# A linear-attention layer with a feed-forward branch: four tiles per weight slice at the start, and the context one tile further behind the scores

## What was changed

The ramp multiplies slices of v for tiles 0 and 1, then 2 and 3, then all four, and slices of the FFN likewise; TensorE multiplies zeros (into pS, which is overwritten later) before x is there. x tiles 2 and 3 are loaded after the first slices of Wv have landed, and tiles 4 and 5 only after the first slice of Wk. The bias load goes to GpSimd's queue, behind the FFN weights, and GpSimd clips the first four tiles. In the ramp's key and query chains the squares and head sums of the next tile are issued between the steps of the present one. After the ramp, context(t - 1) comes right behind scores(t), and the mix of a tile comes one attended tile later; the masked scores get two buffers, x three slots instead of four. At the end the mix of tile 30 stands between context(31) and mix(31).

```diff
-XS = 4
+XS = 3
...
+        def busy(n):
+            for _ in range(n):
+                pe.matmul(pS[:, :], sT[:, 0:128], sT[:, 0:512], start=True, stop=True)
...
-                        s0 = half * D + h01 * 512 + i * 128
+                        s0 = (t % 2) * 2 * D + half * D + h01 * 512 + i * 128
...
+        def attend(t):
+            scores(t)
+            if t > 0:
+                context(t - 1)
+
+        pe.wait_ge(zeros_done, 1)
+        busy(16)
         pe.wait_ge(ident_done, 1)
         turn_x(0)
+        busy(4)
         turn_x(1)
-        slices("v", Wv, (0, 1), value_slice)
-        for t in range(2, LEAD):
-            xnT_ready(t)
-            project("v", Wv, t, 0)
-            project("v", Wv, t, 1)
-        slices("y", Wf, (0, 1), ffn_slice)
+        busy(3)
+        slices("v", Wv, (0, 1), 0, 4, value_slice)
+        turn_x(2)
+        slices("v", Wv, (0, 1), 4, 6, value_slice)
+        turn_x(3)
+        slices("v", Wv, (2,), 0, 6, value_slice)
+        slices("v", Wv, (3,), 0, 6, value_slice)
+        slices("v", Wv, (0, 1, 2, 3), 6, 8, value_slice)
+        slices("y", Wf, (0, 1), 0, 3, ffn_slice)
+        slices("y", Wf, (2, 3), 0, 3, ffn_slice)
+        slices("y", Wf, (0, 1, 2, 3), 3, 8, ffn_slice)
+        slices("k", Wk, (0,), 0, 8, key_slice)
         first_betas()
-        for t in range(2, LEAD):
-            project("y", Wf, t, 0)
-            project("y", Wf, t, 1)
-        slices("k", Wk, (0,), key_slice)
...
-        for t in range(LEAD + 4, NTL):
-            beta_logits(t)
-            scores(t - 1)
+        for t in range(LEAD, NTL):
+            todo = scored(t, NTL)
+            beta_logits(t)
+            if t > LEAD:
+                attend(todo[0])
             project("k", Wk, t, 0)
             project("k", Wk, t, 1)
             project("q", Wq, t, 0)
-            context(t - 1)
             project("q", Wq, t, 1)
+            if t == LEAD:
+                scores(0)
             project("v", Wv, t, 0)
             project("v", Wv, t, 1)
+            if len(todo) == 2:
+                mix(todo[0] - 1)
+                attend(todo[1])
             if t == LAST:
                 break
             project("y", Wf, t, 0)
             project("y", Wf, t, 1)
-            mix(t - 1)
-        mix(LAST - 1)
-        scores(LAST)
+            if t > LEAD:
+                mix(todo[-1] - 1)
+        mix(LAST - 2)
+        attend(LAST)
         project("y", Wf, LAST, 0)
         project("y", Wf, LAST, 1)
         context(LAST)
+        mix(LAST - 1)
         mix(LAST)
...
-        for t in range(LEAD):
-            square(("k", t, 0), n)
-            square(("k", t, 1), n + 1)
-            n += 2
-            rk_of(t)
+        for t in range(LEAD):
+            if t + 1 < LEAD:
+                square(("k", t + 1, 0), n + 2)
+            rk_of(t)
+            if t + 1 < LEAD:
+                square(("k", t + 1, 1), n + 3)
+            n += 2
...
-        for t in range(LEAD):
-            head_sums(ssk, t, n, 0)
-            head_sums(ssk, t, n + 1, 1)
-            n += 2
-            guard(ssk, t, n, guard_k)
-            key_factor(t)
-            keys(t)
+        for t in range(LEAD):
+            n += 2
+            guard(ssk, t, n, guard_k)
+            if t + 1 < LEAD:
+                head_sums(ssk, t + 1, n, 0)
+            key_factor(t)
+            keys(t)
+            if t + 1 < LEAD:
+                head_sums(ssk, t + 1, n + 1, 1)
+            if t == 0:
+                stats(LEAD)
+            if t == 1:
+                shift(LEAD)
...
+        pool.dma_start(bias[:, :], fbi_hbm.broadcast_to([128, D])).then_inc(bias_landed, 16)
         for W, hbm, landed in ((Wk, wk_hbm, wk_landed), (Wq, wq_hbm, wq_landed)):
             for i in range(NT):
                 pool.dma_start(W[:, i * D:(i + 1) * D], hbm[i * 128:(i + 1) * 128, :]).then_inc(landed[i], 16)
+        for t in range(LEAD):
+            pool.wait_ge(frees["y_ev"], 2 * t + 2)
+            pool.tensor_scalar(slot(outt, t, OS), slot(outt, t, OS), CLIP, -CLIP,
+                               ALU.min, ALU.max).then_inc(first_clipped, 1)
...
-        for t in range(LEAD):
-            load(t)
+        load(0)
+        load(1)
+        sp.wait_ge(wv_landed[0], 16)
+        load(2)
+        sp.wait_ge(wv_landed[1], 16)
+        load(3)
+        sp.wait_ge(wk_landed[0], 16)
         sp.dma_start(bb[:, :], bb_hbm.broadcast_to([128, H])).then_inc(bb_landed, 16)
-        sp.wait_ge(wv_landed[NT - 1], 16)
         load(LEAD)
-        sp.dma_start(bias[:, :], fbi_hbm.broadcast_to([128, D])).then_inc(bias_landed, 16)
-        load(LEAD + 1)
-        turn_x(LEAD)
-        for t in range(LEAD):
-            turn_k(t)
-        turn_q(0)
-        turn_x(LEAD + 1)
-        for t in range(1, LEAD):
-            turn_q(t)
+        turn_k(0)
+        turn_k(1)
+        turn_x(LEAD)
+        turn_k(2)
+        load(LEAD + 1)
+        turn_k(3)
+        turn_q(0)
+        turn_q(1)
+        turn_q(2)
+        turn_q(3)
+        turn_x(LEAD + 1)
         load(LEAD + 2)
-        load(LEAD + 3)
...
-            for a in attended(t, NTL):
-                store(a)
+            if t > LEAD:
+                for a in scored(t, NTL):
+                    store(a - 1)
+        store(LAST - 1)
```

More of the change, by code:

```diff
@@ L29, with scored @@
 CS = 2
-def attended(t, ntl):
+def scored(t, ntl):
     if t < LEAD:
@@ L75, in bank_tables @@
         first("v", "v_ev", t)
-    for t in range(2):
+    for t in range(LEAD):
         first("y", "y_ev", t)
+    first("k", "kh_done", 0)
     add(("b", 0), 7, "z_done", 1)
-    for t in range(2, LEAD):
-        first("y", "y_ev", t)
-    for t in range(LEAD):
+    for t in range(1, LEAD):
         first("k", "kh_done", t)
@@ L91, in context @@
             turn(("c", t, half), "ctx_ev", 2 * t + half + 1)
+    def attend(t):
+        score(t)
+        if t > 0:
+            context(t - 1)
     for t in range(LEAD, ntl):
-        todo = attended(t, ntl)
+        todo = scored(t, ntl)
         turn(("b", t), "z_done", t - LEAD + 2)
+        if t > LEAD:
+            attend(todo[0])
+        pair("k", "kh_done", t)
+        pair("q", "qh_done", t)
         if t == LEAD:
-            pair("k", "kh_done", t)
-            pair("q", "qh_done", t)
             score(0)
-            pair("v", "v_ev", t)
-            context(0)
-            pair("y", "y_ev", t)
[L103 to L113, removed]
-            pair("y", "y_ev", t)
[L115 to L119, removed]
-            context(t - 1)
[L121 to L131, removed]
+        pair("v", "v_ev", t)
+        if len(todo) == 2:
+            pair("w", "w_add", todo[0] - 1)
+            attend(todo[1])
+        if t == ntl - 1:
+            pair("w", "w_add", t - 2)
+            attend(t)
+            pair("y", "y_ev", t)
+            context(t)
+            pair("w", "w_add", t - 1)
+            pair("w", "w_add", t)
+        else:
+            pair("y", "y_ev", t)
+            if t > LEAD:
+                pair("w", "w_add", todo[-1] - 1)
     return number, bank_of, before
@@ L173, in build_program @@
     vt = nc.alloc_sbuf_tensor("vt", [128, KS * D], BF16)
-    sT = nc.alloc_sbuf_tensor("sT", [128, 2 * D], BF16)
+    sT = nc.alloc_sbuf_tensor("sT", [128, 4 * D], BF16)
     ctxT = nc.alloc_sbuf_tensor("ctxT", [128, CS * D], BF16)
@@ L237, in build_program @@
     clipped = new_sem("clipped")
+    first_clipped = new_sem("first_clipped")
+    zeros_done = new_sem("zeros_done")
     x_in = new_sem("x_in")
@@ L285, in turn_x, with slices @@
             ins.then_inc(bank_full, 1)
[L287 to L291, removed]
+        def slices(kind, W, tiles, d0, d1, there):
+            for di in range(d0, d1):
+                there(di)
                 for t in tiles:
@@ L303, in slices @@
                             ins.then_inc(bank_full, 1)
+        def busy(n):
+            for _ in range(n):
+                pe.matmul(pS[:, :], sT[:, 0:128], sT[:, 0:512], start=True, stop=True)
         def value_slice(di):
-            if di >= 4 and di - 2 < LEAD:
-                turn_x(di - 2)
             pe.wait_ge(wv_landed[di], 16)
@@ L423, in pe_program @@
             project("k", Wk, t, 1)
-        slices("q", Wq, (0,), query_slice)
+        slices("q", Wq, (0,), 0, 8, query_slice)
         for t in range(1, LEAD):
@@ L427, in pe_program @@
             project("q", Wq, t, 1)
-        t = LEAD
-        beta_logits(t)
[L430 to L442, removed]
+        for t in range(LEAD, NTL):
+            todo = scored(t, NTL)
             beta_logits(t)
-            scores(a)
+            if t > LEAD:
+                attend(todo[0])
             project("k", Wk, t, 0)
@@ L447, in pe_program @@
             project("q", Wq, t, 0)
-            context(a)
             project("q", Wq, t, 1)
+            if t == LEAD:
+                scores(0)
             project("v", Wv, t, 0)
             project("v", Wv, t, 1)
[L452 to L457, removed]
```

(187 more changed lines are left out.)

## The program it belongs to

```python
xn = layernorm(x)                                    # x: 16 x 2048 x 1024, float32
q, k, v = xn @ Wq, xn @ Wk, xn @ Wv                  # 16 heads of 64
beta = sigmoid(xn @ Wb + bb)
q, k = l2norm(q), l2norm(k)                          # per head
scores = einsum('blhd,bthd->bhlt', q, k) * beta(t)   # no softmax
scores = scores * tril(ones(L, L))
attn = einsum('bhlt,bthe->blhe', scores, v) @ Wo
w = (weights >= 0) * 2 - 1                           # weights of the FFN, by sign only
y = clip((xn @ w.T) * scale + bias, -100, 100)
out = x + attn + y
```

## Where the time went without the edit

| | |
|---|---|
| time, median of 3 | 666.2 us (665.46 to 667.06) |
| profiled execution | 667.18 us, span of the slowest core 665.5 us |
| spans of the 8 cores | 660.0 to 665.5 us |
| TensorE matmul busy | 636.4 us (96%), 4832 instructions recorded |
| VectorE, ScalarE, GpSimd busy | 437.4 (66%), 272.0 (41%), 52.3 us (8%) |
| chain that ended last | TensorE 82%, DMA 8%, VectorE 4%, ScalarE 2%, GpSimd 2%, issue 2% |
| HBM | 55.12 MB read, 16.78 MB written |

### One profiled run, no edit

The page is one execution under the profiler, slowest core; times in us unless marked ns, Lnnn a source line. Parts: engine busy times, 40 slices in busy tenths (PEclk is TensorE's granted clock), DMA queues, the critical chain, the costliest instruction groups (busy, mean ns, idle before and its releaser), DMA issues.

```text
span 665.5 us, 14353 instructions; the slowest of 8 cores (660.0 to 665.5 us)
## 1 busy us (share of the span) xinstructions
PE 636.4 (96%) x4832; PEld 311.6 (47%) x4832; DVE 437.4 (66%) x820; ACT 272.0 (41%) x629; POOL 52.3 (8%) x79
## 2 busy tenths in 40 slices
PE   2969979999999999999999999999999999999997
PEld 1424434555555454555544445554545555454553
DVE  6167777667666766666677666667666666766565
ACT  3303333543444344444443444444444443444440
POOL 6050020001010000000000000000000000000000
PEclk9969998999999999999999999999999999999999
DMA  7999798486575555555655665556545665655534
GB/s 166 209 294 170 114 154 202 89 191 97 128 180 116 128 109 118 130 128 129 118 126 122 104 128 135 130 109 125 130 107 132 128 129 111 131 91 99 111 80 111
DMA packets 117382, 88.26 MB, mean 133 GB/s; under 512 B 99648, under 2 KB 99648, under 8 KB 117312
## 3 DMA queue, kind: packets, MB, share of 16 engines
q1 hardware_dynamic: 106800, 58.22, 37.7%
q0 software_dynamic: 10512, 29.14, 25.1%
HBM read 55.12 MB, written 16.78 MB: 108 GB/s over the span
## 4 chain that ended last, share of the span: by engine, by line
PE 82%; DMA 8%; DVE 4%; ACT 2%; POOL 2%; issue 2%; ACTq 0%; DVEq 0%; SPq 0%; POOLq 0%
PE pB L340 57%; PE pB L352 16%; DMA outt<-wfT 4%; DMA Wk<-wk 3%; PE pB L367 3%; PE pB L387 3%; PE pB L394 2%; PE pS L403 1%; DVE ssq L685 1%; DVE ssk L685 1%; DVE qh L698 1%; PE pB L332 1%; POOL Wv L895 1%; POOL Wk L905 1%; ACT sq L520 1%
## 5 line engine op out<-in xcount | busy, mean ns | idle before, releaser
L352 PE MATMUL pB<-Wo,ctxT 128*128 128x512 bf16 x512 | 115.7, 379 | 1.1 <-ACT ctxT L542 0.9
L340 PE MATMUL pB<-Wq,xnT 128*128 128x512 bf16 x488 | 114.7, 380 | 0.0
L340 PE MATMUL pB<-Wk,xnT 128*128 128x512 bf16 x488 | 110.3, 380 | 0.0
L340 PE MATMUL pB<-Wv,xnT 128*128 128x512 bf16 x472 | 109.0, 385 | 0.0
L340 PE MATMUL pB<-Wf,xnT 128*128 128x512 bf16 x472 | 106.7, 379 | 0.0
L520 ACT ACTIVATE sq<-pB 128x512 f32<-128x512 f32 x126 | 74.6, 597 | 60.1 <-PE pB L340 55.9
L731 DVE TENSOR_TENSOR sT<-pB,mask 128x512 bf16<-128x512 f32 x128 | 79.1, 679 | 0.8 <-PE pB L367 0.4
L352 PEld LDWEIGHTS pB<-Wo,ctxT 128*128 128x128 bf16 x512 | 49.8, 98 | 61.1 <-issue 1.6
L685 DVE TENSOR_REDUCE ssq<-sq 128x8 f32<-128x512 f32 x64 | 43.3, 684 | 46.7 <-ACT sq L520 46.7
L340 PEld LDWEIGHTS pB<-Wv,xnT 128*128 128x128 bf16 x472 | 46.7, 99 | 57.5 <-issue 3.4
L340 PEld LDWEIGHTS pB<-Wf,xnT 128*128 128x128 bf16 x472 | 45.7, 98 | 54.5
(11 more groups left out here) (84 smaller groups left out, 532.7 us busy)
## 6 DMA issues: line engine op xcount, KB each, us to landing
xf<-x SPq DMA_DIRECT2D x32, 512.0 KB, 4.4
outt<-x POOLq DMA_DIRECT2D x31, 512.0 KB, 6.0
out<-outt SPq DMA_DIRECT2D x31, 512.0 KB, 2.8
outt<-wfT POOLq DMA_DIRECT2D x8, 512.0 KB, 26.2
Wv<-wv POOLq DMA_DIRECT2D x8, 256.0 KB, 15.7
Wk<-wk POOLq DMA_DIRECT2D x8, 256.0 KB, 17.6
Wq<-wq POOLq DMA_DIRECT2D x8, 256.0 KB, 26.6
Wo<-wo POOLq DMA_DIRECT2D x8, 256.0 KB, 10.1
```

The lines of the kernel that those rows point to most:

```text
L340: ins = pe.matmul(b, slot(xnT, t, XTS, di * 128, di * 128 + 128), W[:, di * D + j * 512:di * D + j * 512 + 512], start=(di == 0), stop=(di ...
L352: ins = pe.matmul(b, slot(ctxT, t, CS, p * 128, p * 128 + 128), Wo[:, p * D + j * 512:p * D + j * 512 + 512], start=(p == 0), stop=(p == P ...
```

## Forecast, written ahead of the run

TensorE was taken to bound the steady part, Wk's load the ramp. Gains of 5, 3.4 and 2.6 us made 11; the end's 3 lost and 0.9 regained left 8.9, taken as 7.5: 658.7 us, range 653.5 to 664.0.

## On the chip

New time over old: 1.0156, so slower.

| | before | after |
|---|---|---|
| time, median of 4 | 666.63 us | 676.98 us |
| ratio | | 1.0156 (1.0136 to 1.0176) |
| profiled execution | 667.18 us | 676.86 us |
| spans of the 8 cores | 660.0 to 665.5 us, mean 662.7 | 671.1 to 675.0 us, mean 673.2 |
| last addition on VectorE, mean of the cores | 660.1 us | 665.9 us |

A forecast was written before the change was run, and what follows sets the result against it.

The forecast's parts named there:

- Wk 5 us sooner: Ramp: Wk's load lands 5 us earlier because the loads of tiles 4 and 5 come behind its first slice.
- the ramp's sum: Ramp: forecast gain of 11 us, from Wk's earlier load, the idle time taken back and the low clock taken back.
- The idle 3.4 us: TensorE's idle time between 90 and 100 us, to be taken back as key and query chains keep up: 3.4 us.
- the low clock, 2.6 us: Ramp: most of TensorE's low clock taken back; sixteen 512-column matmuls took 6.01 us where 2.4 GHz needs 3.4.
- The one warning at that place: Ramp: tile 5's transpose waits behind all four query transposes, so 7.5 us was taken instead of net 8.9.
- The end 3 us worse: End: the last store starts about 3 us later, behind tile 30's mix, x-add and store.
- The 0.9 us of waiting before the last mix: End: the context wait, now hidden behind tile 30's mix, gives back 0.9 us.
- The steady part was given nothing: From 300 to 450 us TensorE is busy throughout at full clock, so reordering scores, context and mix gains nothing.
- The strongest way to the other side: Wk no earlier, tile 5's transpose stalls TensorE at low clock, ramp gains nothing: 668.5 us; chance of slower 0.09.

## Review

### Why the prediction was wrong

**The cause of the loss.** The changed kernel takes 1.56% more than the one before, and this comes from two places. At the end, x is added to tile 30 by an accumulating DMA that can start only after that tile's mix, and the mix now stands right before the last one; the last tile's stores wait in the same in-order queue behind tile 30's. With x added to that tile by VectorE, and nothing else altered, the ratio fell from 1.0156 to 1.0063, and the time from the last addition to the end of the span from 7.3 to 2.6 us. At the start of the steady part, tile 6's x is loaded behind the query transposes and tile 5's statistics stand ahead of tile 4's keys, so that TensorE waits at the first scores and again at the first context. The load had stood behind query transposes before the change too; by the traces it costs time now because the context has moved behind tile 4's FFN product and needs its bank. With the load early and the statistics behind the keys, the ratio fell to 1.0067. With all three edits (the x addition, the load, the statistics) it was 0.9986 (0.9972 to 1.0000): this is the loss, and what is left of the change is worth between nothing and 0.3%.

**Wk 5 us sooner: the wrong step of the ramp's sum.** The prediction took the load of Wk as what bounds the ramp, and subtracted its earlier landing from the end. On the slowest core Wk came 4.4 us sooner, and step 4 began at 85.9 us for 87.1; in the mean of the cores it began no sooner at all, at 84.9 for 84.1 (83.5 to 86.1 over the six kernels measured with this ramp). The bound had been read from one core: before the change only three of eight had waited for the last slices of Wk, since the FFN of tiles 2 and 3 filled the time. With the FFN done early TensorE waits there (5.2 us on the slowest core), and its granted clock falls to 0.50, so that the key projections behind it start at half speed. In the mean of the cores these 48 products began 0.8 us sooner (59.2 for 60.0) and took 1.6 us longer (11.9 for 10.4). When zeros were multiplied meanwhile, in the kernel with all three edits, the products took 10.4 us again and step 4 began 1.4 us sooner; yet step 5 did not (107.5 us for 107.0), mostly because TensorE then waited there for tile 5's transpose, 1.4 us in the mean, and the time showed no gain (ratio 0.9985 beside 0.9986).

**The idle 3.4 us and the low clock, 2.6 us, were to be taken back: wrong.** That gap does not end with a weight but with the keys of tile 4, which free the bank that the scores need; it is a chain of VectorE and ScalarE. The prediction looked at the squares and head sums within the ramp and did not ask what now stands behind them: tile 5 is loaded 50 us later than before, so its statistics and normalisation move from ahead of the key chain into that one (the squares of tile 4's keys start 4.6 us behind the last queries, not 0.9). The wait grew to 7.4 us, and TensorE reached the second half of the first scores at 100.1 for 95.1 us in the mean, 5.0 later; the half clock behind the gap stayed (0.50 from 99 to 104 us on the slowest core).

**The one warning at that place was near, but named the wrong thing.** It took 1.4 us off the sum because the transpose of tile 5 would stand behind four query transposes. They did hold SyncE's queue (one of them for 10.5 us), but in the changed kernel the harm came by what stood last in that queue, the load of tile 6; TensorE waited for tile 5's transpose only in kernels where tile 5's statistics had been moved. Moving tile 5's statistics alone won nothing (1.0161), since the context's wait rose from 2.4 to 5.0 us; moving the load alone gave 1.0100.

**The end 3 us worse: right mechanism, too small.** It was 4.7 in the mean of the cores. The accumulating DMA was taken with the 5.5 us it had needed before; after the change the store behind it left 6.3 us after the issue, and tile 31's last store 1.3 us behind that. So on the slowest core the last store left 4.7 us after the last addition, where before it left with it, and it took 3.2 us to the end of the span, not 2.5. The 0.9 us of waiting before the last mix did go.

**The steady part was given nothing: nearly right.** On the slowest core nine steps took 174.65 us before and 173.92 after, 0.08 us each, about 2 us over the run.

**The strongest way to the other side** stood at 668.5 us (666.2 + 3 - 0.9 is 668.3). It added a stalled ramp to the worse end, which is the right picture, but only let the ramp's gain vanish; it did not let the ramp lose.

### What to carry to other kernels

Before a wait is counted as won, follow the engines that feed the next wait, and list all that the change moves into their queues: work that leaves an idle stretch can come back at a place where someone waits for it. When one wait is removed, look for the next one behind it before its time is counted. A transfer that nobody needs yet still belongs ahead of the queue entries that can block, and the last tile but one needs its slow tail (an accumulating DMA, a store) well ahead of the last one's. Read what bounds a ramp from all cores, since the slowest core's gate need not be the others'.

### What the runs showed of the hardware

On the slowest core after, the last two of the ramp's four query transposes held SyncE's queue for 2.69 and 10.52 us, where the first two took 1.22 us each, as such an issue does later in the run; whatever stood behind them in that queue waited, whether it was a transpose or not. Why they are held was not tried.

TensorE's clock went to 0.50 after the waits for single slices of Wk (from 57 to 63 us on the slowest core after), though two products ran between them. In the run with zeros, 40 products of 512 columns took from 58.75 to 67.38 us on one core, 215.8 ns each, which is the upper level of 2.4 GHz. The Trainium skill, in "TensorE: Matmul & The Clock Gate", Part 1, gives 215.7 ns from start to start at that level; the trace agrees.
